# Seven runs of identity multiplies on TensorE, a reordered first stage and a moved copy of the biases

## What was changed

In the first stage ScalarE loads its table for the square root ahead of x, takes the second half of the tiles' sums and squares after the first half has been normalized, and copies the edges' attributes in the middle of the sort; VectorE takes the second half's root behind its first batch and the mean of the attributes behind the one-hot tiles. In the first routed layer the bias transpose follows the search's transposes, and ScalarE in place of VectorE copies it out of PSUM. `keep_clock` is called in seven fronts more, each time with 512 columns: 18 and 8 times around the filling of the slots in the first routed layer; 25 times in the front of the second graph layer; 85 times at the start of the second routed layer, 3 times at each of its ten tiles and once more, and 30 times before its tokens; 85 times at the start of the third graph layer; 45 times at the start of the last stage and 26 times before that stage's tokens.

```diff
--- before.py
+++ after.py
@@ -496,7 +496,7 @@
                 pe.wait_ge(*norm.copied.at(k + 1))
                 pe_products(k, k % 2, norm.tile(k))
             pe.wait_ge(*attributes.at(1))
-            pe.matmul(g.PS[0:TP, 6, 0:4], g.ones[0:TP, 0:TP], am[:], start=True, stop=True).then_inc(*summed.up())
+            pe.matmul(g.PS[0:TP, 1, 0:4], g.ones[0:TP, 0:TP], am[:], start=True, stop=True).then_inc(*summed.up())
             pe.wait_ge(*evac.at(NT))
             for j in range(NB):
                 pe_counts(j)
@@ -602,6 +602,8 @@
             dve.wait_ge(*p.at(ONES))
             for j in range(NB):
                 dve_onehots(j)
+            dve.wait_ge(*summed.at(2))
+            dve.tensor_scalar(mean[:], g.PS[0:TP, 1, 0:4], 1.0 / E, None, ALU.mult).then_inc(*v.up())
             dve.wait_ge(*kept.at(3 * NB))
             dve.tensor_copy(g.deg[:, 0:1], C[:, 0, N:N + 1]).then_inc(*v.up())
             dve.tensor_tensor(g.deg[:, 1:NT], C[:, 1:NT, N], C[:, 0:NT - 1, N], ALU.subtract).then_inc(*v.up())
@@ -642,8 +644,8 @@
             dve.wait_ge(*p.at(MADE))
             for i in range(EC // BATCH):
                 dve_place(i)
-            dve.wait_ge(*summed.at(2))
-            dve.tensor_scalar(mean[:], g.PS[0:TP, 6, 0:4], 1.0 / E, None, ALU.mult).then_inc(*v.up())
+                if i == 0:
+                    dve_root(1)
             dve.wait_ge(*sorted_.at(EC // BATCH))
             slots = g.PS[:, 7, 0:2 * NB * CH].rearrange("p (n k) -> p n k", k=2)
             dve.tensor_scalar(order[:, 0, :], slots[:, :, 1], -1.0, 0.0, ALU.add, ALU.max).then_inc(*made.up())
@@ -655,7 +657,6 @@
         def dve_program():
             dve_positions()
             dve_edge_terms()
-            dve_root(1)
             dve_sort()
             dve_counts()
             dve_slot_rows()
@@ -684,7 +685,7 @@
             step(dve.reciprocal(n.rs[:, one], n.rs[:, one]))
             n.dve_load(t)
 
-        def act_statistics(i):
+        def act_sums(i):
             half, step = range(HALF * i, HALF * (i + 1)), Chain(act, row_steps)
             cols = slice(HALF * i, HALF * (i + 1))
             act.wait_ge(*x_in[i].at(32))
@@ -692,6 +693,10 @@
                 ins = act.activation(H[:, t, :], g.X[:, t, :], ACT.Copy, accum_out=total[:, t:t + 1])
             step(ins)
             step(act.activation(minus[:, cols], total[:, cols], ACT.Identity, scale=-1.0 / D))
+
+        def act_squares(i):
+            half, step = range(HALF * i, HALF * (i + 1)), Chain(act, row_steps)
+            cols = slice(HALF * i, HALF * (i + 1))
             for t in half:
                 ins = act.activation(H[:, t, :], g.X[:, t, :], ACT.Square, bias=minus[:, t:t + 1],
                                      accum_out=total[:, t:t + 1])
@@ -719,22 +724,27 @@
 
         def act_program():
             act.wait_ge(*p.at(READY))
-            for i in range(2):
-                act_statistics(i)
+            act.activation(shift[:, 0:1], eps[:], ACT.Sqrt)
+            act_sums(0)
+            act_squares(0)
             act_load(0)
             act_load(1)
+            act_sums(1)
             for k in range(NT):
                 norm.act_copy(k)
                 if k + 2 < NT:
                     act_load(k + 2)
                 if k:
                     act_take(k - 1)
+                else:
+                    act_squares(1)
+                if k == HALF:
+                    act.wait_ge(*src_in.at(32))
+                    act.activation(E8[:, :, 0], srci[:], ACT.Copy)
+                    for a in range(4):
+                        ins = act.activation(E8[:, :, 2 + a], ea[:, :, a], ACT.Copy, accum_out=am[:, a:a + 1])
+                    ins.then_inc(*attributes.up())
             act_take(NT - 1)
-            act.wait_ge(*src_in.at(32))
-            act.activation(E8[:, :, 0], srci[:], ACT.Copy)
-            for k in range(4):
-                ins = act.activation(E8[:, :, 2 + k], ea[:, :, k], ACT.Copy, accum_out=am[:, k:k + 1])
-            ins.then_inc(*attributes.up())
             act.wait_ge(*made.at(2))
             for j in range(NB):
                 act_totals(j)
@@ -980,7 +990,7 @@
         self.marked, self.summed = s.sig("masks_made"), s.sig("counts_summed")
         self.cleared, self.made, self.filled = s.sig("cleared"), s.sig("onehots"), s.sig("slots_chosen")
 
-    def pe_program(self):
+    def pe_program(self, beside, room_read):
         pe, g, ne, R = self.g.nc.tensor, self.g, self.ne, len(self.SHIFTS)
         for t in range(NT):
             if t % 5 == 0:
@@ -989,6 +999,7 @@
                                self.wide[:, t, :, :].rearrange("p e i -> p (e i)"), g.ident[0:TP, 0:TP])
             if t in (3, NT - 1):
                 ins.then_inc(*self.turned.up())
+        beside()
         for r in range(R):
             pe.wait_ge(*self.enough.at(r + 1))
             pe.matmul(g.PS[:, 5, r:r + 1], self.same[:].rearrange("p e i -> p (e i)"), self.cond[:],
@@ -996,6 +1007,7 @@
         pe.wait_ge(*self.found.at(1))
         pe.transpose(g.PS[0:TP, 6, 0:128], self.base[:].bitcast(F32).to_broadcast([128, TP]),
                      g.ident[:]).then_inc(*self.spread.up())
+        pe.wait_ge(*room_read.at(1))
         pe.matmul(g.PS[0:self.half, 7, :], g.zeros[0:1, 0:self.half], g.zeros[0:1, :], start=True, stop=True)
         pe.wait_ge(*self.marked.at(1))
         pe.matmul(g.PS[0:self.half, 6, 0:2 * self.VALUES], g.zeros[0:1, 0:self.half], g.zeros[0:1, 0:2 * self.VALUES],
@@ -1004,7 +1016,9 @@
         pe.matmul(g.PS[0:TP, 0, 0:2 * NT * ne], self.tri[:], marks, start=True, stop=True)
         pe.matmul(g.PS[0:TP, 1, 0:2 * NT * ne], self.ones[:], marks, start=True,
                   stop=True).then_inc(*self.summed.up())
+        keep_clock(g, g.PS[:, 3, :], 18)
         self.pe_fill(0, self.SOON)
+        keep_clock(g, g.PS[:, 3, :], 8)
 
     def pe_fill(self, first, end):
         pe, g, width = self.g.nc.tensor, self.g, 2 * self.VALUES
@@ -1308,10 +1322,12 @@
                                     start=False, stop=True, skip_group_check=True)
             ins.then_inc(*mm2.up())
 
-        def pe_program():
+        def pe_biases():
             pe.wait_ge(*biases.at(32))
             pe.transpose(g.PS[:, 7, 0:128], b1r[:], g.ident[:]).then_inc(*b1s.up())
-            search.pe_program()
+
+        def pe_program():
+            search.pe_program(pe_biases, b1t)
             pe_tokens(0)
             for e in range(NE):
                 pe_clear(e)
@@ -1336,7 +1352,6 @@
             elif e >= 2:
                 pe.wait_ge(*ev.at(4 * (e - 1)))
             else:
-                pe.wait_ge(*b1t.at(1))
                 pe.wait_ge(*listed.at(2))
             for c in range(KC):
                 for k in range(2):
@@ -1362,6 +1377,8 @@
             act.activation(table_room[:], rt.norm.rs[:], ACT.Exp)
             rt.act_softmax()
             search.act_program()
+            act.wait_ge(*b1s.at(1))
+            act.activation(b1T[:].rearrange("p e m -> p (e m)"), g.PS[:, 7, 0:128], ACT.Copy).then_inc(*b1t.up())
             act.wait_ge(*b1t.at(1))
             for e in range(NE):
                 for k in range(Q):
@@ -1416,8 +1433,6 @@
             dve.memset(search.first[:, :, 0:1], 0.0).then_inc(*rt.v.up())
             rt.dve_softmax(rk.dve_low)
             rank, L = rk.dve_program(dve, step, rt.L), rt.L
-            dve.wait_ge(*b1s.at(1))
-            dve.tensor_copy(b1T[:].rearrange("p e m -> p (e m)"), g.PS[:, 7, 0:128]).then_inc(*b1t.up())
             step(dve.tensor_scalar(rank[:], rank[:], 2.0, None, ALU.is_lt))
             step(dve.tensor_tensor(L[:], L[:], rank[:], ALU.mult))
             step(dve.tensor_scalar(rank[:], rank[:], -1.0, None, ALU.add))
@@ -1549,6 +1564,7 @@
         for h in range(2):
             ins = pe.transpose(g.PS[0:HC, 7, h * 128:(h + 1) * 128], dcol[:, h, :], g.ident[:])
         ins.then_inc(*targets_turned.up())
+        keep_clock(g, g.PS[:, 6, :], 25)
         for k in range(AHEAD):
             norm.pe_turn(k)
         pe.wait_ge(*loaded.at(16))
@@ -2073,7 +2089,15 @@
             ins.then_inc(*down.up())
 
         def pe_program():
-            rt.pe_logits()
+            keep_clock(g, g.PS[:, 6, :], 85)
+            rt.norm.pe_turn(0)
+            for k in range(NT):
+                if k + 1 < NT:
+                    rt.norm.pe_turn(k + 1)
+                keep_clock(g, g.PS[:, 6, :], 3)
+                pe.wait_ge(*rt.norm.copied.at(k + 1))
+                rt.pe_products(k, k % 2, rt.norm.tile(k))
+            keep_clock(g, g.PS[:, 6, :], 3)
             pe.wait_ge(*p.at(5))
             pe.wait_ge(*chosen.at(1))
             flat = mask[:].rearrange("p t e -> p (t e)")
@@ -2083,6 +2107,7 @@
             for t in range(NT):
                 ins = pe.matmul(g.PS[:, 7, 0:SB], low_hot[:, t, :], high_hot[:, t, :], start=(t == 0), stop=(t == NT - 1))
             ins.then_inc(*sorted_.up())
+            keep_clock(g, g.PS[:, 6, :], 30)
```

(3 more changed lines are left out.)

## The computation

```python
edge_index = jnp.stack([src, dst])
deg = jnp.maximum(jax.ops.segment_sum(jnp.ones(dst.shape, jnp.float32), dst, num_segments=1250), 1.0)
x = x + _L0_gnn_ref(_layernorm(x, axis=-1), edge_index, L0_gnn_W, L0_gnn_b)
x = x + _L0_ffn_ref(_layernorm(x, axis=-1)[None], ...)[0]      # 8 experts, the two best of each token, gelu
x = x + _L1_gnn_ref(_layernorm(x, axis=-1), edge_index, edge_attr_4, ...)   # attention over the edges, 4 heads
x = x + _L1_ffn_ref(_layernorm(x, axis=-1)[None], ...)[0]      # 8 experts, the best of each token
x = x + _L2_gnn_ref(_layernorm(x, axis=-1), edge_index, ...)   # two attention layers of 1,024 features
x = x + _L2_ffn_ref(_layernorm(x, axis=-1)[None], ...)[0]
x = x + _L3_gnn_ref(_layernorm(x, axis=-1), src, dst, deg, ...)
x = x + _L3_ffn_ref(_layernorm(x, axis=-1)[None], ...)[0]      # 32 experts, each takes its best tokens
```

## Baseline

| what | value |
|---|---|
| median of the timed runs | 2720.7 us |
| the profiled execution, its own time | 2717.46 us |
| its span in the profile | 2715.5 us |
| TensorE matmul busy | 2359.9 us, 87% |
| VectorE busy | 1536.1 us, 57% |
| ScalarE busy | 852.7 us, 31% |
| GpSimd busy | 623.3 us, 23% |
| mean granted TensorE clock | 0.933 of full speed |

### One profiled run, no edit

How to read it: one execution, slowest core, us unless ns; L and a number is a source line. 1 busy time by engine, 2 the same in 40 slices (tenths; PEclk the granted TensorE clock), 3 DMA queues, 4 the chain that set the end, 5 groups by cost and what they waited for, 6 DMA issues and landing times. The chain is left out here.

```text
span 2715.5 us, 30988 instructions
## 1 busy us (share of the span) xinstructions
PE 2359.9 (87%) x10599; PEld 1501.1 (55%) x10599; DVE 1536.1 (57%) x3406; ACT 852.7 (31%) x1928; POOL 623.3 (23%) x667
## 2 busy tenths in 40 slices
PE   5998939999967999956879999999999889869886
PEld 3455429999954777735534554445544434445442
DVE  8898363333544888863269995629952644521000
ACT  4354001111113888831124662036621100111100
POOL 1000624656304667601210000000001001022212
PEclk9999969999987999986989999999999889979998
DMA  2002475797835888806355553125534142469995
GB/s 80 1 1 85 108 241 176 242 303 256 286 87 160 237 234 241 215 2 243 110 182 185 171 174 110 49 87 170 169 87 144 51 149 72 157 238 369 368 372 187
DMA packets 165707, 461.52 MB, mean 170 GB/s; under 512 B 24838, under 2 KB 57590, under 8 KB 159697
## 3 DMA queue, kind: packets, MB, share of 16 engines
q1 hardware_dynamic: 120269, 348.33, 37.0%
q0 software_dynamic: 36928, 96.11, 13.4%
q10 hardware_dynamic: 8356, 15.11, 1.5%
HBM read 407.29 MB, written 51.99 MB: 169 GB/s over the span
## 5 line engine op out<-in xcount | busy, mean ns | idle before, releaser
L2397 PE MATMUL psum<-x_res,HH 125*128 125x512 f32 (+1 forms) x960 | 348.3, 522 | 10.6 <-DVE x_res L2601 9.9
L2397 PEld LDWEIGHTS psum<-x_res,HH 125*128 125x128 f32 x960 | 180.4, 191 | 168.1 <-issue 144.4
L899 POOL DMA_INDIRECT recd<-edge_records,edge_slots x160 | 193.0, 1206 | 255.6 <-issue 222.7
L1873 ACT ACTIVATE hg<-hg,ex 128x129 f32<-128x129 f32 x784 | 235.2, 389 | 1.6
L1698 POOL DMA_INDIRECT hg<-HT,srcidx x196 | 195.3, 997 | 134.4 <-POOLq L80 70.9
L2387 PE MATMUL psum<-W,XO 128*125 128x512 f32 x480 | 208.8, 596 | 0.0
L1830 PE MATMUL psum<-hg,Dh 128*125 128x258 f32 x784 | 186.1, 391 | 2.1 <-ACT hg L1873 2.1
L1297 PE MATMUL psum<-xgT,w 128*128 128x187 f32 x1024 | 171.0, 326 | 3.8 <-DMA w<-in_L_ffn_w 3.7
L1297 PEld LDWEIGHTS psum<-xgT,w 128*128 128x128 f32 x1024 | 164.0, 192 | 8.8 <-DMA w<-in_L_ffn_w 6.1
L1306 PE MATMUL psum<-sums_room,w 128*128 128x187 f32 x1024 | 166.1, 322 | 0.0
L1306 PEld LDWEIGHTS psum<-sums_room,w 128*128 128x128 f32 x1024 | 162.9, 190 | 0.0
(11 more groups left out here) (602 smaller groups left out, 3871.9 us busy)
## 6 DMA issues: line engine op xcount, KB each, us to landing
w<-in_L_ffn_w SPq DMA_DIRECT2D x64, 1024.0 KB, 14.3
wd<-in_L_ffn_W_down SPq DMA_DIRECT2D x24, 2560.0 KB
MK<-CT SPq DMA_DIRECT2D x80, 625.0 KB, 3.9
wu<-in_L_ffn_W_up SPq DMA_DIRECT2D x8, 2730.0 KB, 19.4
wd_ahead<-in_L_ffn_W_down SPq DMA_DIRECT2D x6, 2560.0 KB
rows<-ROWS POOLq DMA_DIRECT2D x24, 625.0 KB, 7.3
DH<-hot ACTq DMA_DIRECT2D x49, 250.0 KB, 5.6
Dh<-DH SPq DMA_DIRECT2D x49, 250.0 KB, 3.7
```

The lines of the kernel that those rows point to most:

```text
L899: g.nc.gpsimd.indirect_dma_start(out=g.recd, out_offset=bass.IndirectOffsetOnAxis(ap=g.posi[:, c:c + 1], axis=0), in_=g.E8[:, c, :], in_of ...
L1873: ins = act.activation(heads[:, h, :], heads[:, h, :], ACT.Copy, scale=ex[j % 2][:, c, h:h + 1])
L2397: return pe.matmul(flat[:, at:at + x1 - x0], HH[:, k, h * DH + c * 128:h * DH + c * 128 + 128], z[n % 4][:, x0:x1], start=(k == 0 and i < ...
```

## Measured

Run time stayed within half a per cent, up by 0.38%.

The changed kernel takes 2733.57 us (median of 8 runs, 2731.13 to 2735.52); the kernel before, run beside it, takes 2721.68 us. The ratio is 1.0038 with a 95% interval of 1.0028 to 1.0049: slower, by about 10 us by the ratio and 11.9 us by the medians.

What follows compares the result with a forecast made beforehand. The prediction took TensorE (87% busy) to bound most of the kernel, waiting for VectorE in the fronts. Terms summed as 22.5 - 12 = +10.5 us, slower, about 2731 us; range 2718 to 2740 us.

Steps and rivals of the forecast that it cites:

- The barrier releases TensorE only when VectorE's last work is done: Three stage starts: the barrier releases engines at 1218.3, 1370.2 and 2187.5 us; first transposes delayed about 12, 17.5 and 8.6 us.
- The price of 0.2 us at the full clock: Identities on TensorE: a 512-column bfloat16 multiply takes about 0.2 us at full clock, reckoned twice that at half clock.
- nine at the half clock: Opening identities: some 9 run at half clock, so 85 take about 20 us and 45 about 11.5 us.
- The second routed layer: delay of 12 us: Its front: about 12 us late; full clock returns some 5 us over ten tiles and 3 us behind them: +4 us.
- The third graph layer: delay of 17.5 us: Its start: first transposes about 17.5 us late, full clock gives back 2 to 3 us: +14.5 us.
- The last stage: delay less what the clock gives back: Its start: about 8.6 us late; clock returns 2 us, the 26 fitting identities 2.8 us: +4 us.
- The first stage: -7 us: End of sort: VectorE's 7.05 us wait goes, about 5.5 us won, plus 1.3 us from early table load: -7 us.
- The first routed layer: -4 us: Slot filling: 18 and 8 identities mostly fit and bring the first products to the full clock: -4 us.
- the second graph layer: -1 us: The stage with 25 identities in its front: a saving of 1 us.
- The rival that the forecast named: Stage starts: barrier does not hold TensorE; only some 25 us savings count, 2696 us; chance of over 0.2% faster 0.14.

## Afterwards

### Why the prediction was right, and where its terms were off

**The main cause.** The changed kernel is slower because 215 identity multiplies (the openings: 85, 85 and 45) were put at the start of three stages, behind the barrier that ends the stage before, and hold up the stage's first transposes. With them taken away the kernel took 2712.0 us instead of 2733.6; by the ratios to the kernel before it went from 0.4% slower to 0.3% faster. With the same 215 moved ahead of the barrier it took 2705.4 us, and with them alone in the kernel before it took 2748.8 us against 2718.4. The forecast was 2731 us, slower, for this reason.

**The total was closer than its terms.** The forecast had 22.5 us lost in the three stages and 12 us saved elsewhere, +10.5 us. The profiles have 30.0 us lost and 17.4 us saved, +12.6 us. Both sides were too small, by 7.5 and 5.4 us, and that they offset each other is luck.

**The barrier releases TensorE only when VectorE's last work is done, so the long idle times cannot be filled from behind it.** Right. It had the first transposes 12, 17.5 and 8.6 us later; the trace has 11.6, 18.7 and 9.6. The price of 0.2 us at the full clock was read from a group of 588 multiplies of which a quarter have 228 columns and not 512. Taken as it stands it gives, with nine at the half clock, 19 and 11 us for the openings and not the 20 and 11.5 that were written. Identities of 512 columns took 0.218 us where TensorE had just been busy (85 in 18.51 us), and 0.43 us at the half clock (three added 1.28 us to a tile). No row of before showed the nine. From the half clock 85 took 19.9 and 21.3 us and 45 took 12.6: counted by what each run is longer than 0.218 us apiece, about 6 to 13 multiplies ran at the half clock. The Trainium skill, page "TensorE: Matmul & The Clock Gate", section "Wait — 56ns, not 53.3ns?", gives 426.7 ns at the lower and 215.7 ns at the higher clock for a matmul of 512 columns back to back. An estimate from these two figures, with 6 to 13 at the lower clock, is 19.6 to 21.1 us for 85; the trace, from which these counts come, has 19.9 and 21.3.

**The second routed layer: delay of 12 us, 5 given back over the tiles and 3 behind them, +4 us.** This was the term that was furthest off, by 5.2 us: it is +9.2 us. The ten tiles gave back 2 us and not 5 (22.9 us from the first transposes to the end of the last product, 24.6 before). They ran at 1.90 us each, where 2.41 us stood before and 5 us over ten tiles had been reckoned, until the issues of ScalarE's DMAs that store each tile's rows grew from 0.26 to 3.92 us and held the copies of the last tiles; TensorE idled, and its last products fell back to the half clock (1.84 us instead of 0.94). Behind the tiles 0.7 us came back, because the 30 identities took 9.2 us and the tokens' transposes followed them directly. The forecast also had the three identities at each tile as cheap because the clock would be high. With the openings gone the clock stays at half through that front, and these identities by themselves lengthen the layer from 151.5 to 162.2 us. Either set of identities alone costs this layer 9 to 11 us (160.6 us with only the opening, 162.2 with only those at the tiles), and both together no more (161.1 us).

What the forecast did not look at is the store of the rows: in the kernel before, the gather behind this front started 49.0 us behind the barrier and waited for these stores. With 28 identities in place of 85, which end as the rows come, the tiles ran at 1.90 us with no delay, and the gather still started at 49.3 us and the layer took 152.0 us. A full clock in this front was worth nothing except against a delay that the identities themselves had made.

**The third graph layer: delay of 17.5 us, 2 to 3 given back, +14.5 us.** Measured +13.7. The front itself (the transposes and the first small products) was 17.0 us late (the products behind it began 39.6 us behind the barrier and not 22.6); of this 3.3 us was given back in the attention, where TensorE's waits for VectorE fell from 9.9 to 6.6 us.

**The last stage: delay less what the clock gives back, and 2.8 us from the 26 identities before the tokens, +4 us.** Measured +7.1. The front lost 8.0 us, not 6.6. The 26 did fit and gave 2.4 us: the 16 transposes of the first tokens took 1.2 us and not 1.9, and the 88 products behind them 11.93 us and not 13.58. The other 1.5 us came from the stretch behind and is within what this stage varies by: with no identities in it at all it took 528.0 us in one profile and 531.9 in another.

**The first stage: -7 us, of it 5.5 from VectorE's wait at the end of the sort and 1.3 from the table loaded early.** Measured -10.9, and with this stage's new order alone in the kernel before -11.2 us in the stage and 2709.6 us in all. The wait of 7.05 us went as forecast. Two things were missed. The sort began 2.7 us earlier and not 1.3: ScalarE loaded its table at 0.8 us, ahead of x, so that x's sums began 1.1 us earlier, and did not load another before the root, which took 1.28 us. TensorE also no longer paused for long behind the sort, so it began the one-hot products at the full clock (granted 1.00 from 99 to 111 us, where it was 0.75 from 106 to 118 us before).

**The first routed layer: -4 us; the second graph layer: -1 us.** Measured -5.5 and +0.5. The 18 and 8 identities brought the experts' first products to the full clock: 32 of them in 5.3 us instead of 7.4. In the second graph layer no gain can be seen: across the eight profiles it took 440.4 to 443.9 us, with and without its 25 identities.

**The rival that the forecast named**, identities that run in the old idle time, with a kernel of 2696 us, is what moving them ahead of the barrier tried: 2705.4 us, most of the savings without the loss. (The forecast's own terms for it, 12 us saved and some 15 given back, add up to 27 us and 2693 us.) The clock that the identities were to carry over was lost again in the 8.8 us until the rows came, and in the second routed layer the stores of the rows left nothing to gain.

### What to carry to other kernels

Idle time that a profile shows ahead of a stage's first matmul is only partly that stage's: find the barrier's release in the first DMA issue of the stage, and fill no more than what lies behind it. Work that keeps the clock high is free only while it ends before the engine is wanted, and short multiplies between small pieces need not raise the clock by themselves; where it is low they run at twice their price (0.43 us and not 0.218 here). When a front is made faster, look at what the other engines do in it, here a DMA issue between two copies, and at what the work behind it waits for, here a gather that waited for stored rows, before counting any gain.

### What the runs showed of the hardware

- TensorE can be busy all the time and stay at the lower of its two clocks. In the kernel without the openings it was busy 38.27 of 38.30 us in the front of the second routed layer, with transposes, products of 8 columns and three identities per tile, at a granted clock of 0.50. With the openings ahead of the barrier the same instructions ran at the half clock for the first transposes and identities only, and from the second tile on at the full clock. What makes the difference is open: each of the two was profiled once. The Trainium skill, page "TensorE: Matmul & The Clock Gate", section "What's actually happening", says that "the default state is throttled, and activity releases the throttle"; the 38 us at 0.50 show that a busy share near 100% in the profile did not release it here.
- The same stream can run at either clock, by what stood ahead of it. Before, the transposes and products of 8 columns of that front kept TensorE busy for 24.60 of 24.70 us at 0.50. With 85 identities ahead of them and none between them, they ran at 1.00 from 1237.8 to 1246.6 us, and behind an idle time of 1.91 us at 0.50 until the end of the front.
- A DMA issue on ScalarE's queue took from 0.26 to 3.92 us for the same store of 250 KB, and held the next activation for that time. While the layer's weights loaded (16 transfers of 512 KB on another queue), all but the first of ten stores took 0.26 us each where a tile took 3.69 us; at 2.41 us per tile the eighth and later ones were longer, at 1.90 us those from the fifth or sixth on, at 1.26 us those from the fifth on. The busy share of the DMA engines does not set it (full at an issue of 0.26 us, 0.35 at one of 3.92 us). That the stores pile up when they are issued faster than they are carried out fits this, but is not shown.
- A full clock was lost over 8.8 us of idle time: eight transposes took 1.93 us behind it, and 1.02 us directly behind identities.
